# Distance attention: its gate in the bank of its values, outputs that wait per key tile, and the value-output fold inside the first expert layer

**Profiler page.** How to read it: one execution, slowest core, us unless ns; L and a number is a source line. 1 busy time by engine, 2 the same in 40 slices (tenths; PEclk the granted TensorE clock), 3 DMA queues, 4 the chain that set the end, 5 groups by cost and what they waited for, 6 DMA issues and landing times. The chain is left out here.

```text
span 1458.9 us, 32120 instructions
## 1 busy us (share of the span) xinstructions
PE 1356.0 (93%) x10628; PEld 1015.9 (70%) x10628; DVE 972.3 (67%) x1924; ACT 726.3 (50%) x1243; POOL 251.7 (17%) x497
## 2 busy tenths in 40 slices
PE   5978999999899999999987799999898999899998
PEld 4865666656477655566657688888787788778886
DVE  5766888888622788888859767666655555565555
ACT  2322777777622377777752255454442442344444
POOL 4100112122110122232324302101221221000000
PEclk8995999999999599999998799999999999999999
DMA  8996667877475467877742000000000000000000
GB/s 269 372 389 183 150 176 192 198 197 193 118 233 207 108 160 181 200 193 189 190 119 96 22 13 0 1 0 1 1 1 0 1 1 0 1 16 29 14 29 29
DMA packets 103723, 163.14 MB, mean 112 GB/s; under 512 B 11424, under 2 KB 54048, under 8 KB 102368
## 3 DMA queue, kind: packets, MB, share of 16 engines
q1 hardware_dynamic: 102752, 161.29, 39.0%
q0 software_dynamic: 896, 0.92, 0.3%
HBM read 94.01 MB, written 67.63 MB: 111 GB/s over the span
## 5 line engine op out<-in xcount | busy, mean ns | idle before, releaser
L870 DVE TENSOR_REDUCE block_max<-bank 128x4 f32<-128x512 f32 x640 | 407.8, 683 | 94.7 <-PE bank L927 93.8
L844 ACT ACTIVATE attn_probs<-bank 128x512 f32<-128x512 f32 x640 | 347.7, 598 | 189.0 <-PE bank L927 187.3
L1301 PE MATMUL bank<-xt_sb,expert_parts_sb 128*128 128x512 f32 (+1 forms) x1536 | 366.6, 398 | 3.9 <-POOL tail_ones L1433 2.3
L1301 PEld LDWEIGHTS bank<-xt_sb,expert_parts_sb 128*128 128x128 f32 x1536 | 287.6, 189 | 72.1 <-POOL tail_ones L1433 2.4
L934 PE MATMUL bank<-k,q 48*128 48x512 f32 (+3 forms) x1024 | 313.4, 403 | 23.1 <-PEq L277 12.6
L947 PE MATMUL bank<-q,k 49*128 49x512 f32 (+3 forms) x1024 | 300.7, 371 | 2.6 <-DMA q<-q_parts 1.8
L1311 ACT ACTIVATE spare<-bank,ffn_bias 128x512 f32<-128x512 f32 x256 | 175.6, 688 | 217.7 <-PE bank L1301 190.4
L1320 DVE SCALAR_TENSOR_TENSOR spare<-spare,ffn_share 128x512 f32<-128x512 f32 x224 | 167.0, 756 | 116.7 <-ACT spare L1311 116.2
L947 PEld LDWEIGHTS bank<-q,k 49*128 49x128 f32 x1024 | 164.7, 192 | 100.4 <-ACT attn_probs L844 88.1
L927 PE MATMUL bank<-later,pick 64*128 64x128 bf16 (+2 forms) x1280 | 203.8, 244 | 0.0
L934 PEld LDWEIGHTS bank<-k,q 48*128 48x128 f32 x1024 | 171.0, 198 | 43.4 <-DVE block_max L870 23.9
(11 more groups left out here) (135 smaller groups left out, 1451.8 us busy)
## 6 DMA issues: line engine op xcount, KB each, us to landing
k<-k_parts SPq DMA_DIRECT2D x128, 192.0 KB, 3.6
q<-q_parts SPq DMA_DIRECT2D x128, 192.0 KB, 3.7
attn_v<-v_ones SPq DMA_DIRECT2D x64, 256.0 KB, 3.9
weighed<-attn_raw SPq DMA_DIRECT2D x64, 256.0 KB, 2.0
q_parts<-qkv_out_parts SPq DMA_DIRECT2D x16, 512.0 KB, 5.8
k_parts<-qkv_out_parts SPq DMA_DIRECT2D x16, 512.0 KB, 5.0
v_ones<-qkv_v SPq DMA_DIRECT2D x8, 1024.0 KB, 7.5
spare<-weighed SPq DMA_DIRECT2D x32, 256.0 KB, 4.1
```

The source lines that it names most:

```text
L844: act.activation(probs[r % 2][:, u, :], exp_bank[exp_bank_of(r, u)][:, :], ACT.Exp, scale=SCALE).then_inc(s_exp_read, 1)
L870: dve.tensor_reduce(out, blocks, AX.X, ALU.max).then_inc(s_max_read, 1)
L1301: mm = pe.matmul(self.unit_bank[u % 4][:, :], self.sh.expert_parts[wi][:, k, e, m * P:(m + 1) * P], self.sh.xt[:, xi, k, bass.ds(S * b, S) ...
```

**Starting point.**

| What | Value |
| --- | --- |
| Median time | 1459.39 us |
| Profiled execution: its time, its span | 1460.4 us, 1458.9 us |
| TensorE (PE) busy | 1356.0 us, 93% of the span |
| VectorE (DVE), ScalarE (ACT), GpSimd (POOL) busy | 972.3, 726.3, 251.7 us |
| Stretch 835 to 1020 us, first expert layer | PE busy 184.85 of 185, granted clock 0.99 |
| Stretch 1020 to 1050 us, start of the attention | PE 24.79 of 30, clock 0.89 |
| Stretch 1102 to 1241 us, attention, steps 2 to 6 | PE 129.92 of 139, DVE 73.16, clock 0.99 |
| Stretch 1241 to 1263 us, its last step | PE 17.62 of 22, clock 0.92 |
| Stretch 1293 to 1450 us, second expert layer | PE 157.00 of 157, clock 1.00 |
| One output tile and its successor's start on the chain | 1.85 us (eight matmuls) |
| The fold: 12 matmuls of three passes, 4 of the bias row | 1.59 us, 1.03 us |
| One expert unit | 1.40 us (six matmuls) |

**Computes.**

```python
def _L0_attn_b_ref(x, Wq, bq, Wk, bk, Wv, bv, Wo, bo):
    q = x @ Wq + bq
    k = x @ Wk + bk
    v = x @ Wv + bv
    q_sq = jnp.sum(q * q, axis=-1)
    k_sq = jnp.sum(k * k, axis=-1)
    qk = jnp.einsum('bqd,bkd->bqk', q, k)
    dist_sq = q_sq[:, :, None] + k_sq[:, None, :] - 2.0 * qk
    scores = jnp.exp(-GAMMA * dist_sq)
    attn = jax.nn.softmax(scores, axis=-1)
    out = jnp.einsum('bqk,bkd->bqd', attn, v)
    return out @ Wo + bo

def _L0_ffn_ref(x, gate_w, gate_b, expert_w, expert_b):
    gate = jnp.einsum('bsd,ed->bse', x, gate_w) + gate_b
    _, idx = jax.lax.top_k(gate, TOP_K)            # TOP_K = 2 of 8 experts
    counts = jnp.zeros((E,)).at[idx.reshape(-1)].add(1.0)
    expert_out = jax.nn.relu(jnp.einsum('bsd,ehd->bseh', x, expert_w) + expert_b)
    return jnp.einsum('bseh,e->bsh', expert_out, counts) / idx.size

x = x + _L0_ffn_ref(_layernorm(x), ...)
x = x + _L0_attn_b_ref(_layernorm(x), ...)
x = x + _L0_ffn_ref(_layernorm(x), ...)
```

**Modification.** The gate of the distance attention is multiplied into the second projection bank, which held half of the values, and waits for the copies of these values; in the last step and for the last batch it stays in the first score bank. The wait for the gate's reader moves from ahead of the scores to ahead of the second projection. The outputs wait for the probabilities of one key tile at a time, and the wait for the low part of the layer norm moves behind the first output tile. In the last step two units of the second expert layer run ahead of the outputs. The fold, with its copies and bias row, moves into batch 6 of the first expert layer.

```diff
-    def multiply(self, pe, b, tiles=range(TT)):
+    def multiply(self, pe, b, tiles=range(TT), bank=None):
+        bank = self.bank if bank is None else bank
         if not is_first(b) and 0 in tiles:
...
                 for k in range(KT):
-                    mm = pe.matmul(self.bank[:, at:at + columns], self.sh.xt[:, xi, k, bass.ds(S * b + P * j, P)],
+                    mm = pe.matmul(bank[:, at:at + columns], self.sh.xt[:, xi, k, bass.ds(S * b + P * j, P)],
                                    self.sh.gate_parts[:, k, 0:columns], start=(xi == 0 and k == 0),
...
-    def keep(self, dve, b):
+    def keep(self, dve, b, bank=None):
+        bank = self.bank if bank is None else bank
         dve.wait_ge(self.s_made, b + 1)
-        halves = self.bank[:, 0:2 * NE * TT].rearrange("p (t i e) -> p t i e", i=2, e=NE)
+        halves = bank[:, 0:2 * NE * TT].rearrange("p (t i e) -> p t i e", i=2, e=NE)
         gates = self.sh.gates[:, bass.ds(TT * b, TT), :]
...
         ln = LayerNorm(nc, ctx, sh, "dist_ln", sh.psum[6:8], sh.xt_part(0), sh.xt_part(1), at.tokens)
-        gate = Gate(sh, "dist_gate", score_bank[0])
+        gate = Gate(sh, "dist_gate", unit_bank[1])
         LAST = B - 1
+        FOLD_AT = B - 2
+        def folds(b):
+            return isinstance(b, int) and b == FOLD_AT
         ALL, EARLY, LATE = slice(0, TT * B), slice(0, TT * LAST), slice(TT * LAST, TT * B)
...
                             split_weights(act, None, raw[:, :, c * D:(c + 1) * D], wp[0][:, c], None, sh.s_dist_w, 16, s_whi, None, 0)
+                        if folds(b) and u == 6:
+                            act.wait_ge(s_folded, KT)
+                            for k in range(KT):
+                                act.copy(wp[0][:, 2, k, :], fold_bank[k][:, 0:D]).then_inc(s_fold_hi, 1)
                         if not first and u == 13:
...
                 project(0, 0)
-                act.wait_ge(s_folded, KT)
-                for k in range(KT):
-                    act.copy(wp[0][:, 2, k, :], fold_bank[k][:, 0:D]).then_inc(s_fold_hi, 1)
                 ln1.take_hi(act, LAST, 0)
...
+                def finish_fold():
+                    for k in range(KT):
+                        dve.wait_ge(s_fold_hi, k + 1)
+                        dve.tensor_tensor(wp[1][:, 2, k, :], fold_bank[k][:, 0:D], wp[0][:, 2, k, :].bitcast(F32),
+                                          ALU.subtract).then_inc(s_fold_lo, 1)
+                    dve.wait_ge(s_bias_made, 1)
+                    dve.tensor_tensor(bias_row[:, :], bias_row[:, :], score_bank[0][:, 0:D], ALU.add).then_inc(s_bias_row, 1)
                 def step1(b, p, half, first, last):
+                    if folds(b):
+                        dve.wait_ge(s_const, 32)
+                        for k in range(KT):
+                            dve.tensor_scalar(bv_rows[:, k, :], ones[:, :], bias_sb[:, QK + k:QK + k + 1], None,
+                                              ALU.mult).then_inc(s_bv, 1)
                     for u in range(EU):
                         ffn1.add(dve, b, p, u)
+                        if folds(b) and u == 7:
+                            finish_fold()
                         if not first:
...
-                def finish_fold():
-                    for k in range(KT):
-                        dve.wait_ge(s_fold_hi, k + 1)
-                        dve.tensor_tensor(wp[1][:, 2, k, :], fold_bank[k][:, 0:D], wp[0][:, 2, k, :].bitcast(F32),
-                                          ALU.subtract).then_inc(s_fold_lo, 1)
-                    dve.wait_ge(s_bias_made, 1)
-                    dve.tensor_tensor(bias_row[:, :], bias_row[:, :], score_bank[0][:, 0:D], ALU.add).then_inc(s_bias_row, 1)
                 def low(b, p, u):
...
                             low(b, p, u)
-                    if is_first(b):
-                        finish_fold()
-                    elif not is_first(b - 1):
+                    if not is_early(b):
                         ln.take_lo(dve, b - 2, 0)
...
-                dve.wait_ge(s_const, 32)
-                for k in range(KT):
-                    dve.tensor_scalar(bv_rows[:, k, :], ones[:, :], bias_sb[:, QK + k:QK + k + 1], None, ALU.mult).then_inc(s_bv, 1)
+                low(0, 0, 0)
                 ffn1.add_residual(dve, LAST)
                 ln1.moments(dve, LAST, (ffn1.s_added, KT * B))
-                for u in range(2):
-                    low(0, 0, u)
+                low(0, 0, 1)
                 ln1.normalise(dve, LAST)
...
                     if not first:
-                        gate.keep(dve, b - 1)
+                        gate.keep(dve, b - 1, score_bank[0] if last else None)
                 each_batch(dve, step, head=2)
...
                 ffn2.add_beats(dve, EARLY, 1)
-                gate.keep(dve, LAST)
+                gate.keep(dve, LAST, score_bank[0])
                 dve.wait_ge(gate.s_kept, B)
...
+                def fold():
+                    pe.wait_ge(s_wlo, 4)
+                    pe.wait_ge(ln1.s_lo, KT * FOLD_AT - KT)
+                    for n in range(KT):
+                        three_pass(fold_bank[n][:, 0:D], lambda i, k: wp[i][:, 2, k, n * P:(n + 1) * P],
+                                   lambda i, k: wp[i][:, 3, k, :]).then_inc(s_folded, 1)
+                    pe.wait_ge(s_bv, KT)
+                    pe.wait_ge(ffn1.s_added, KT * FOLD_AT)
+                    for k in range(KT):
+                        mm = pe.matmul(score_bank[0][:, 0:D], bv_rows[:, k, :], raw[:, k, 3 * D:4 * D],
+                                       start=(k == 0), stop=(k == KT - 1))
+                    mm.then_inc(s_bias_made, 1)
                 def step1(b, p, half, first, last):
...
                         ffn1.unit(pe, b, u)
+                        if folds(b) and u == 5:
+                            fold()
+                        if folds(b) and u == 13:
+                            pe.wait_ge(s_fold_lo, KT)
+                            pe.wait_ge(s_bias_row, 1)
                         if first and u == 5:
...
-                def fold():
-                    pe.wait_ge(s_wlo, 4)
-                    pe.wait_ge(ln1.s_lo, KT * LAST)
-                    for n in range(KT):
-                        three_pass(fold_bank[n][:, 0:D], lambda i, k: wp[i][:, 2, k, n * P:(n + 1) * P],
-                                   lambda i, k: wp[i][:, 3, k, :]).then_inc(s_folded, 1)
-                    pe.wait_ge(s_bv, KT)
-                    pe.wait_ge(ffn1.s_added, KT * B)
-                    for k in range(KT):
-                        mm = pe.matmul(score_bank[0][:, 0:D], bv_rows[:, k, :], raw[:, k, 3 * D:4 * D],
-                                       start=(k == 0), stop=(k == KT - 1))
-                    mm.then_inc(s_bias_made, 1)
-                    pe.wait_ge(s_fold_lo, KT)
                 def project(b, p):
...
                             pe.wait_ge(ffn1.s_relu, EU * B + u - 3)
-                            if u % KT == 0:
-                                pe.wait_ge(s_wlo, u // KT + 1)
                         if not is_first(b) and u < 2:
                             pe.wait_ge(s_vw, 2 * b - 1 + u)
+                        if u == 1 and b > 2:
+                            pe.wait_ge(gate.s_kept, b - 2)
                         if not is_early(b) and u >= 2:
...
                             ffn1.turn_back(pe, LAST, LAST % 2)
-                    if is_first(b):
-                        fold()
-                    elif not is_first(b - 1):
+                    if not is_early(b):
                         pe.wait_ge(s_q_norm, b)
...
                 project(0, 0)
+                pe.wait_ge(ln1.s_lo, KT * LAST)
                 norm_keys(0)
...
                     pe.wait_ge(s_lo, QK * (b + 1))
-                    if first:
-                        pe.wait_ge(s_bias_row, 1)
-                    if not is_early(b):
-                        pe.wait_ge(gate.s_kept, b - 1)
                     for t in range(TT):
...
                         ln.turn(pe, b - 1)
-                    if not first:
-                        pe.wait_ge(ln.s_lo, KT * b)
-                        pe.wait_ge(s_exponent, TT * b + TT)
-                    pe.wait_ge(s_probs, TT * b + TT)
                     pe.wait_ge(s_ones, 3)
...
                         pe.wait_ge(s_lo, QK * (b + 2))
+                    else:
+                        for u in range(2):
+                            ffn2.unit(pe, 0, u)
                     for j in range(TT):
...
                         for t in range(TT):
+                            if j == 0:
+                                pe.wait_ge(s_probs, TT * b + t + 1)
                             mm = pe.matmul(out_bank[j % 2][:, 0:VC], probs[:, t, j * P:(j + 1) * P], vw[p][:, t, :],
...
                         mm.then_inc(s_out, 1)
+                        if j == 0 and not first:
+                            pe.wait_ge(ln.s_lo, KT * b)
                         if j == 0 and not last:
...
```

(11 more changed lines are left out.)

**Effect.** Run time went down by 1.4%.

The kernel after takes 1442.24 us, the median of four runs (1440.22 to 1447.52), where the kernel before takes 1460.5 us (1458.61 to 1461.93). The ratio is 0.986 with a 95% interval of 0.9833 to 0.9887: 18 us, or 1.4%, faster, well clear of the noise. The profiled execution took 1442.54 us, its span is 1441.0 us against 1458.9.

A forecast was written before the change was run, and what follows sets the result against it. TensorE was taken to bound the kernel where the change acts, so only filling or removing its idle time counts. Gains of 11, 1.4, 3.5 and 2.5 us sum to 18.4, giving 1441 us, range 1435 to 1450.

The forecast's parts named there:

- Gate: Start of six attention steps: TensorE's waits, taken as released by VectorE's last gate reading, go; gain 11 us of 11.1.
- The norm's low part: Second attention step: TensorE's 1.6 us wait for the norm's low part also goes, gaining 1.4 us.
- Last step: Last attention step: two expert units fill 3.5 us idle, output matmuls save 1.7, about 1.7 given back; gain 3.5 us.
- The give-back at the transposes: After the last step: the next transposes come too early by about 1.7 us, which is given back.
- Fold: Attention's head: moving the fold counts 6 us, less 2.6 in the first expert layer, less 1 for slowness; gain 2.5.
- Clock, the rival: Attention's 190 us: granted clock 0.88 instead of 0.99 would cost 24 us, ending at 1465; slower by over 0.2%: 0.03.

**Why the prediction was right, and where its terms were off.**

The forecast was 1441 us within 1435 to 1450, and 1442.24 us was measured. The ground was right: TensorE bounds this part and only its idle time counts. The main cause of the outcome is the pair of waits that TensorE lost in the steps of the attention: the one for VectorE's reading of the gate, ahead of the scores, and the one for the low part of the layer norm, ahead of the outputs. With only the gate put back the kernel took 0.9927 of the time of the kernel before (1454.0 us), with only the wait for the layer norm put back 0.9923 (1454.7 us), against 0.986 (1442.2 us) with both moved; from batch 6 of the first expert layer to the end of the traces that is 8.4 and 9.1 us more. Most of the gain needs both moves: a middle step of the attention (steps count from 0 to 7, the middle ones are 2 to 6) took 27.6 us before (29.0 in step 5), 27.15 with the gate alone moved, 27.3 with the gate put back, 27.4 with the wait for the layer norm put back, and 26.1 with everything. Steps 1 to 6 together shrank by 11.8 us of the 17.6.

**Gate, forecast 11 us.** That the gate's reader released the six waits with no named releaser was right: the gate's part alone removed them, and putting the gate back brought back exactly 11.1 us. The size was off: only 8.4 us were gained with the rest of the change in place, and in the kernel before, alone, 4.0 us of waits. The step of the forecast that failed is that the steps would be bound by TensorE's work once the scores start at once. With the scores 1.9 us sooner, VectorE's normalising for the layer norm runs into GpSimd's bias addition. Its four operations, 1.37 us together when they run apart from GpSimd, took 2.90, which pushes the low parts of the next batch's queries and keys behind the end of the value projection; in four of the five middle steps TensorE then lost 0.4 to 0.5 us to a wait, and in each about 0.24 in a slower first output tile. When GpSimd was held back until the normalising was done, the trace was 3.9 us shorter. The trace of the kernel before showed this once: in the second step, which has no gate to wait for, the normalising ran beside GpSimd's addition and took 3.25 us:

```profile
1076.60 2.41 POOL L1463 TENSOR_TENSOR x_res<-x_res,spare 128x1024 f32<-128x1024 f32 x1
1076.88 3.25 DVE L200 TENSOR_SCALAR spare<-x_res,dist_ln_mv,dist_ln_rstd 128x256 f32<-128x256 f32 x4
```

A pair of SBUF ports, says the Trainium skill ("SBUF — State Buffer", "SBUF: two separate sides"), is shared by GpSimd and VectorE's operations in a 2-port mode; whichever starts first holds it for its whole instruction, and the other is blocked. The trace agrees for the normalising: the slow operation began 0.6 us behind GpSimd's and ended 0.15 us behind it.

**The norm's low part, forecast 1.4 us.** This is the term that was mis-sized most. Only the 1.6 us wait of the second step was counted, since the trace before shows no other in the middle of the attention. But that wait was hidden behind the gate's: as soon as the scores start early, it stands in every step (1.1 to 1.5 us in each of the five middle steps when only the gate was moved, in the kernel before). Its move was worth 9.1 us in the trace with all else in place. The two values, 8.4 and 9.1, are not to be added: each holds the part that only both moves together give, as the lengths of a middle step above show. The waits per key tile were not put back by themselves. Together the two terms were forecast at 12.4 us and steps 1 to 6 gave 11.8, about 1.4 of it from the slow stretch below; so the sum came close in part by luck: the gate's term was too large and the norm's too small, and the forecast did not see that the gate's gain could be kept only because the norm's wait moved too.

**Last step, forecast 3.5 us.** 4.0 us were measured, but not by the forecast's way. Filling the idle time with two expert units is worth 0.5 us in the trace: when only these two units were put back behind the outputs, the outputs started sooner, four units instead of two covered the wait of the next transposes, and these started 22.8 instead of 22.3 us behind the start of the step. What counted are the outputs' waits, which now stand per key tile and have the norm's low part behind the first tile: without the two units they cost 1.5 us instead of 3.5, and the eight output matmuls took 2.2 us, not 3.52 at a low clock. With only the norm's wait put back this step was 1.0 us longer; what the waits per key tile give was not measured by itself. The give-back at the transposes was seen (1.4 us against 1.7 forecast), but not that it cancels nearly all of the units' gain.

**Fold, forecast 2.5 us.** With only the fold put back the trace was 2.0 us longer. The transposes of the last batch start 6.3 us sooner, counted from batch 6 and without the fold's own time (forecast 6), the first expert layer carries 2.3 more (forecast 2.6), and a new slow stretch takes 2.1 (forecast 1): transposes 1.97 instead of 1.09 and the first 72 matmuls 15.06 instead of 13.87.

**Clock, the rival.** A lower clock over the whole attention did not come: from 1097 to 1227 us TensorE was busy for 127.97 of 130 us at a granted clock of 1.00; in the kernel before the same steps had 0.99. Where the clock did fall, it fell behind idle time. The rows for the head of the attention and the last step before (stretch, length, busy time and count of TensorE, weight loads, VectorE, ScalarE and GpSimd, then the granted clock, DMA share and GB/s):

```profile
1037.00:1041.80 4.80, 0.44 (x3) 0.04 (x1) 4.80 (x9) 0.26 (x1) 2.25 (x4) 0.82 0.00 0
1041.80:1047.00 5.20, 5.13 (x24) 5.13 (x25) 1.04 (x3) 0.00 (x0) 4.71 (x2) 0.51 0.02 3
...
1247.00:1252.00 5.00, 1.52 (x11) 1.12 (x9) 2.47 (x4) 3.61 (x7) 0.00 (x0) 0.97 0.00 0
1252.00:1255.20 3.20, 3.17 (x8) 2.53 (x9) 0.00 (x0) 0.00 (x0) 0.00 (x0) 0.51 0.02 5
```

and the head of the attention in the kernel after:

```profile
1040.00:1045.40 5.40, 2.36 (x10) 1.19 (x10) 5.37 (x10) 0.00 (x0) 4.47 (x6) 0.77 0.01 3
1045.40:1050.00 4.60, 4.57 (x15) 3.96 (x16) 1.38 (x2) 1.17 (x2) 1.60 (x1) 0.52 0.00 0
```

Behind each stretch in which TensorE was mostly idle, the granted clock was 0.51 or 0.52, the lower of its two levels (1.2 GHz of 2.4), while it was fully busy. The Trainium skill ("TensorE: Matmul & The Clock Gate", "What's actually happening") describes it so: the slow level is the default, and activity lifts it. By that rule less idle time could not cost clock, and the trace agrees. Slow stretches count in the gain as well: 2.3 us at the first values, 1.6 at the last step's outputs and about 1.4 in step 5 are gone and 2.1 at the attention's head are new, together about 3 us of the 17.6.

Left open: step 5 of the kernel before has a slow stretch of its own (its scores and projections took 12.95 us on the chain against 11.3 in the other steps, the whole step 29.01 against 27.61), which gives the change about 1.4 us. The granted clock was 0.50 there from 1187 to 1190 us, behind a wait of 1.91 us that ended at 1185.4. It is absent in the trace with the gate put back, where the same waits of 1.9 us stand, so those waits alone do not make it. Whether each part's worth of 0.5 or 2.0 us is more than the scatter of the timed runs was not settled either; for those two the traces alone speak.

**What to carry to other kernels.**

A wait that is taken away uncovers the next one: before a per-step wait is counted as gain, look for what would stand in its place when the engine starts that much sooner, here a wait for the layer norm that the trace before showed in the second step and in the last, but in none of the five between. Check also what the sooner start lets overlap: an operation on VectorE that used to run behind GpSimd's may now run against it. And filling an idle gap with later work is worth nothing if that work was already covering the next wait.

**What the runs showed of the hardware.**

A VectorE operation of about 0.35 us on 128x256 (four took 1.37 us), SBUF to SBUF, took 1.96 us when it began 0.6 us behind a GpSimd addition of 2.41 us on the same buffer: it ended 0.15 us behind GpSimd's. VectorE's operations that read a PSUM bank beside one SBUF operand kept their 0.69 us in the same stretch. TensorE's six waits without a named releaser ("issue") were waits for a VectorE operation of 0.19 us: moving that dependence removed them, and putting it back brought them back at the same 11.1 us in all.
